# Six of eight batches routed inside the woven last recurrence, two after it, and the waits at the block's end moved

## The diff under test

EARLY goes from 5 to 6, so six batches are routed in the first block and two in the second. The single string for the last weave becomes one string for each engine. Stream `a` now has its first step after four steps of the recurrence instead of seven, and 11 steps instead of one are issued ahead of the recurrence's first scan; behind the last scans, GpSimd's string issues all steps of the recurrence's tail, which hold two reciprocal roots (`pow`), before its last seven steps of scatters. SyncE's waits for the landed x, scatter rows and shared outputs leave the end of the first block and stand in the second, ahead of the loads of the weights. In the second block, the load and statistics of its first batch are issued first, and the 16 stores of empty rows are split between the queues of SyncE and ScalarE.

```diff
-EARLY = 5
+EARLY = 6
-ORDER_END = "rrrrrrrarrrrrrarararararararararararararararararaarararararararararararararararararararararararararararara"
+ORDER_END = dict(
+    tensor="rrrrararaarararaararaararararararararararaarararararararararararararararararaararararararararararrararrararrararra",
+    vector="rrrrararaarararaararaararararararararararaarararararararararararararararararaararararararararararrararrararrararra",
+    gpsimd="rrrrararaarararaararaararararararararararaarararararararararararararararararaarararararararararrarrrrrrrrrraaaaaaa",
+    scalar="rrrrararaarararaararaararararararararararaarararararararararararararararararaararararararararararrararrararrararra",
+)
...
             def store(b):
                 sp.wait_ge(sem["x_final"], at(b, "x_final", 1))
-                sp.dma_start(rows(x3[bass.ds(b, 1)]), x_b[:]).then_inc(sem["x_out"], 16)
+                sp.dma_start(rows(x3[bass.ds(b, 1)]), x_b[:]).then_inc(x_stored, 16)
...
             store(B - 1)
-            sp.wait_ge(sem["x_out"], B * 16)
-            for par in range(2):
-                n = len(range(par, EARLY, 2))
-                sp.wait_ge(rows_out[par], 16 * NT * TOPK * n)
-                sp.wait_ge(e_y_out[par], 16 * n)
...
         @block.sync
         def _(sp):
+            def load_late_x(b):
+                if EARLY + b == B - 1:
+                    sp.wait_ge(x_stored, 16 * B)
+                sp.dma_start(x_tok[b], rows(x3[EARLY + b:EARLY + b + 1])).then_inc(x_in[b], 16)
+
+            if LATE > 1:
+                load_late_x(0)
             sp.dma_start(ident[:], t["c_ident"]).then_inc(loaded, 16)
...
-            for b in range(min(2, LATE)):
-                sp.dma_start(x_tok[b], rows(x3[EARLY + b:EARLY + b + 1])).then_inc(x_in[b], 16)
+            if LATE < 3:
+                load_late_x(LATE - 1)
+            else:
+                load_late_x(1)
...
+            sp.wait_ge(x_stored, 16 * B)
+            for par in range(2):
+                sp.wait_ge(rows_out[par], 16 * NT * TOPK * len(range(par, EARLY, 2)))
+                sp.wait_ge(y_stored[par], 16 * len(range(par, EARLY, 2)))
             load_weights(0)
             for b in range(LATE):
                 for n in weights_of(b):
                     load_weights(n)
             sp.wait_ge(list_ready, 1)
-            end = table_row(mybir.EngineType.SP, 3, slice(0, NE), N_ROWS - P)
-            for e in range(NE):
+            end = table_row(mybir.EngineType.SP, 3, slice(0, NE // 2), N_ROWS - P)
+            for e in range(NE // 2):
                 sp.dma_start(x_rows[bass.ds(end[e], P)], xs[:, GROUP - 1, :]).then_inc(rows_empty, 16)
...
         def _(ve):
             V = nc.vector
             own = Own(ve, own_done, 0)
+
+            def start_stats(b):
+
+                ve.wait_ge(x_in[b % 2], 16 * (b // 2 + 1))
...
+            start_stats(0)
             ve.wait_ge(loaded, 16 * N_LOAD)
...
             ve.wait_ge(const_ready, 2)
-            start_stats(0)
             weights_low(0)
             norm(0)
...
+            sc.wait_ge(list_ready, 1)
+            end = table_row(mybir.EngineType.Activation, 3, slice(NE // 2, NE), N_ROWS - P)
+            for e in range(NE // 2):
+                sc.dma_start(x_rows[bass.ds(end[e], P)], xs[:, GROUP - 1, :]).then_inc(rows_empty, 16)
```

More of the change, by code:

```diff
@@ L100, in weave, with batches_woven @@
     assert not steps["a"] and not steps["r"]
-def batches_woven(eng, order, attention_ffn, rwkv_head, rwkv_tail, expert_rows):
+def batches_woven(eng, order, order_end, attention_ffn, rwkv_head, rwkv_tail, expert_rows):
     weave(order, [(STEPS_A, attention_ffn(0))], [])
@@ L107, in batches_woven @@
         weave(order, [(STEPS_A, attention_ffn(b))], [(STEPS_HEAD, rwkv_head(b - 1)), (STEPS_TAIL, rwkv_tail(b - 1))])
-    weave(ORDER_END, [(STEPS_ROWS, expert_rows())], [(STEPS_HEAD, rwkv_head(B - 1)), (STEPS_TAIL, rwkv_tail(B - 1))])
+    weave(order_end, [(STEPS_ROWS, expert_rows())], [(STEPS_HEAD, rwkv_head(B - 1)), (STEPS_TAIL, rwkv_tail(B - 1))])
 def program(nc, t, out):
@@ L119, in program @@
         rows_out = [ctx.enter_context(nc.semaphore(f"rows_out{i}")) for i in range(2)]
-        mid_token_layers(nc, t, x3, x_rows, y_shared, before, rows_out)
-        expert_layer(nc, t, x3, x_rows, y_rows, y_shared, before, rows_out, out)
+        y_stored = [ctx.enter_context(nc.semaphore(f"y_stored{i}")) for i in range(2)]
+        x_stored = ctx.enter_context(nc.semaphore("x_stored"))
+        mid_token_layers(nc, t, x3, x_rows, y_shared, before, rows_out, y_stored, x_stored)
+        expert_layer(nc, t, x3, x_rows, y_rows, y_shared, before, rows_out, y_stored, x_stored, out)
 class Own:
@@ L143, in end, with mid_token_layers @@
         assert self.n == self.per, f"{self.n} links in a batch, not {self.per}"
-def mid_token_layers(nc, t, x3, x_rows, y_shared, before, rows_out):
+def mid_token_layers(nc, t, x3, x_rows, y_shared, before, rows_out, y_stored, x_stored):
     with ExitStack() as ctx:
@@ L152, in mid_token_layers @@
         bank = [score_banks[i // 2][:, i % 2, :] for i in range(4)] + [ctx.enter_context(nc.psum_tensor(f"bank{i}", [P, 512], F32)) for i in range(4, 8)]
-        sem = {n: ctx.enter_context(nc.semaphore(n)) for n in PER}
+        sem = {n: ctx.enter_context(nc.semaphore(n)) for n in PER if n != "x_out"}
         loaded = ctx.enter_context(nc.semaphore("loaded"))
@@ L163, in mid_token_layers @@
         e_x_in = [ctx.enter_context(nc.semaphore(f"e_x_in{i}")) for i in range(2)]
-        e_y_out = [ctx.enter_context(nc.semaphore(f"e_y_out{i}")) for i in range(2)]
         ident = sb("ident", [P, P])
@@ L369, in load_early_x @@
             def load_early_x(b):
-                sp.wait_ge(sem["x_out"], 16 * (b + 1))
+                sp.wait_ge(x_stored, 16 * (b + 1))
                 sp.dma_start(e_x[b % 2], rows(x3[b:b + 1])).then_inc(e_x_in[b % 2], 16)
@@ L374, in store_shared @@
                 sp.wait_ge(sem["fy_sb"], after("fy_sb", 2 * b + 2))
-                sp.dma_start(rows(y_shared[b:b + 1]), e_y[b % 2]).then_inc(e_y_out[b % 2], 16)
+                sp.dma_start(rows(y_shared[b:b + 1]), e_y[b % 2]).then_inc(y_stored[b % 2], 16)
             sp.wait_ge(sem["a_final"], B)
@@ L780, in expert_rows @@
                 yield from STEPS_ROWS[:8]
-            batches_woven(ve, ORDER["vector"], attention_ffn, rwkv_head, rwkv_tail, expert_rows)
+            batches_woven(ve, ORDER["vector"], ORDER_END["vector"], attention_ffn, rwkv_head, rwkv_tail, expert_rows)
         @block.gpsimd
@@ L861, in expert_rows @@
                         yield name
-            batches_woven(gp, ORDER["gpsimd"], attention_ffn, rwkv_head, rwkv_tail, expert_rows)
+            batches_woven(gp, ORDER["gpsimd"], ORDER_END["gpsimd"], attention_ffn, rwkv_head, rwkv_tail, expert_rows)
         @block.scalar
@@ L964, in rwkv_head @@
                 if not (isinstance(b, int) and b == 0):
-                    sc.wait_ge(sem["x_out"], at(b, "x_out", 0))
+                    sc.wait_ge(x_stored, at(b, "x_out", 0))
                 A(x_b[:], x_tok[:], ACT.Copy).then_inc(sem["x_kept"], 1)
@@ L1031, in expert_rows @@
                     if b >= 2:
-                        sc.wait_ge(e_y_out[b % 2], 16 * (b // 2))
+                        sc.wait_ge(y_stored[b % 2], 16 * (b // 2))
                     for j, src in enumerate((A0, A1)):
@@ L1037, in expert_rows @@
                 yield from STEPS_ROWS[:8]
-            batches_woven(sc, ORDER["scalar"], attention_ffn, rwkv_head, rwkv_tail, expert_rows)
+            batches_woven(sc, ORDER["scalar"], ORDER_END["scalar"], attention_ffn, rwkv_head, rwkv_tail, expert_rows)
         @block.tensor
@@ L1426, in expert_rows @@
                 yield from STEPS_ROWS[:8]
-            batches_woven(pe, ORDER["tensor"], attention_ffn, rwkv_head, rwkv_tail, expert_rows)
+            batches_woven(pe, ORDER["tensor"], ORDER_END["tensor"], attention_ffn, rwkv_head, rwkv_tail, expert_rows)
 PER2 = dict(
@@ L1437, with expert_layer @@
 PER4 = dict(y_odd=1, y_sum=1, y_mean=1, y_normed=1, x_final=1, x_out=16)
-def expert_layer(nc, t, x3, x_rows, y_rows, y_shared, before, rows_out, out):
+def expert_layer(nc, t, x3, x_rows, y_rows, y_shared, before, rows_out, y_stored, x_stored, out):
     with ExitStack() as ctx:
@@ L1634, in _ @@
             own = Own(ve, own_done, 0)
+            def start_stats(b):
+                ve.wait_ge(x_in[b % 2], 16 * (b // 2 + 1))
+                for i in range(NT):
+                    ins = V.bn_stats(st[:, i, :], x_tok[b][:, i, :])
+                own.link(ins, tick)
+                for i in range(NT):
+                    ins = V.bn_aggr(mv[:, i, :], st[:, i, :])
+                own.link(ins)
+                V.tensor_scalar(vare[:], mv[:, :, 1], EPS, None, ALU.add).then_inc(sem["var"], 1)
+            start_stats(0)
             ve.wait_ge(loaded, 16 * N_LOAD)
@@ L1650, in weights_low @@
```

## The program it belongs to

```python
x = x + layernorm(attention(layernorm(x)))      # local window plus latent tokens
x = x + layernorm(ffn_ternary(layernorm(x)))    # gelu, ternary weights
x = x + layernorm(rwkv6(layernorm(x)))          # recurrence over the tokens of a batch, 16 heads of 16
x = x + layernorm(experts(layernorm(x)))

def experts(xt):                                # xt: 4096 tokens x 256
    scores = sigmoid(xt @ gate_w.T)             # 16 experts
    _, idx = top_k(scores + gate_b, 4)
    w = scores[idx] / sum(scores[idx]) * 2.5
    y = sum over the 4 chosen experts e of w_e * (silu(xt @ w1_e.T) * (xt @ w3_e.T)) @ w2_e.T
    return y + shared_expert(xt)
```

## Baseline

| | |
|---|---|
| time, median of 3 | 2318.29 us (2310.95 to 2323.89) |
| the profiled execution's own time | 2312.28 us |
| its span | 2310.5 us |
| busy: TensorE, VectorE, ScalarE, GpSimd | 78%, 69%, 37%, 34% |
| mean granted clock of TensorE | 0.897 |
| last attention's output x_tok normalised for the recurrence | 1676 us |
| first and last scatter of the first block | 1741.1 and 1900.1 us |
| first load of the second block | 1907.9 us |
| first load of an expert's tile | 2009.5 us |

### Profiler output for the unedited kernel

The page is one execution under the profiler, slowest core; times in us unless marked ns, Lnnn a source line. Parts: engine busy times, 40 slices in busy tenths (PEclk is TensorE's granted clock), DMA queues, the critical chain, the costliest instruction groups (busy, mean ns, idle before and its releaser), DMA issues. The chain is left out here.

```text
span 2310.5 us, 32221 instructions
## 1 busy us (share of the span) xinstructions
PE 1813.4 (78%) x10530; PEld 1148.8 (50%) x10626; DVE 1583.8 (69%) x3257; ACT 851.7 (37%) x1804; POOL 785.7 (34%) x627
## 2 busy tenths in 40 slices
PE   0877897899799789979987997898666534499978
PEld 0554454555445445545544554554434324399963
DVE  3224598569659956965895696589569836477756
ACT  0253343335334323524442352434322113366632
POOL 0000043214304321430332143034218874566641
PEclk9788999989999989999998999999877665699989
DMA  4000000000000000000000000000012224676667
GB/s 135 0 1 10 0 2 3 18 1 1 10 11 1 1 20 1 1 10 11 1 1 19 1 1 10 11 1 1 11 36 96 88 95 146 214 228 187 180 209 275
DMA packets 82179, 118.20 MB, mean 51 GB/s; under 512 B 12681, under 2 KB 68813, under 8 KB 81872
## 3 DMA queue, kind: packets, MB, share of 16 engines
q1 hardware_dynamic: 68416, 79.67, 11.2%
q0 software_dynamic: 13056, 35.68, 4.1%
q10 hardware_dynamic: 528, 0.52, 0.1%
HBM read 66.66 MB, written 51.27 MB: 51 GB/s over the span
## 5 line engine op out<-in xcount | busy, mean ns | idle before, releaser
L652 DVE TENSOR_TENSOR_SCAN s_buf<-r_work,kvb 128x512 f32<-128x512 f32 x256 | 352.6, 1379 | 1.8 <-POOL p_buf L830 1.6
L830 POOL TENSOR_TENSOR p_buf<-s_buf,r_work 128x512 f32<-128x512 f32 x128 | 152.8, 1193 | 453.6 <-DVE s_buf L652 446.2
L906 ACT ACTIVATE probs<-bank_s,nmx 128x256 f32<-128x256 f32 (+1 forms) x512 | 186.6, 450 | 109.0 <-DVE nmx L515 107.9
L830 POOL TENSOR_TENSOR r_work<-s_buf,r_work 128x512 f32<-128x512 f32 x128 | 158.1, 1237 | 194.0 <-DVE s_buf L652 193.8
L795 POOL TENSOR_TENSOR rstd<-vare,mhalf 128x4 f32<-128x4 f32 x48 | 48.4, 1008 | 457.9 <-DVE vare L448 457.9
L924 ACT ACTIVATE pt<-bank_s 128x1024 f32<-128x1024 f32 (+1 forms) x128 | 117.5, 918 | 213.6 <-PE bank_s L1214 213.6
L641 DVE TENSOR_TENSOR kvb<-r_work,bank 128x512 f32<-128x512 f32 x256 | 174.5, 682 | 18.0 <-PE bank L1332 10.1
L1877 POOL DMA_INDIRECT y_rows<-w_in_ys,m_y_idx x144 | 141.7, 984 | 86.9 <-ACT w_in_ys L1958 49.9
L515 DVE TENSOR_REDUCE nmx<-bank_s 128x4 f32<-128x1024 f32 (+1 forms) x128 | 137.5, 1075 | 44.7 <-PE bank_s L1164 44.5
L1056 PE MATMUL bank_s<-wmask,ident_b 128*128 128x512 bf16 x340 | 104.7, 464 | 52.3 <-DVE vare L448 34.1
L1331 PE MATMUL bank<-v_hi,sel_v 128*128 128x512 f32 x256 | 128.6, 503 | 17.8 <-DVE kvb L641 11.1
(11 more groups left out here) (398 smaller groups left out, 4254.0 us busy)
## 6 DMA issues: line engine op xcount, KB each, us to landing
m_xs<-x_rows SPq DMA_DIRECT2D x146, 144.0 KB, 2.8
w_lo<-y_rows SPq DMA_DIRECT2D x4, 2048.0 KB, 19.9
w_hi<-y_rows SPq DMA_DIRECT2D x4, 2048.0 KB, 24.2
w_in_ys<-in_w SPq DMA_DIRECT2D x17, 256.0 KB, 4.1
x_new<-in_x SPq DMA_DIRECT2D x8, 512.0 KB, 3.8
x_after_rwkv<-x_b SPq DMA_DIRECT2D x8, 512.0 KB, 3.9
out<-m_x_all SPq DMA_DIRECT2D x8, 512.0 KB, 3.9
m_x_all<-x_after_rwkv SPq DMA_DIRECT2D x7, 512.0 KB, 4.4
```

The costliest lines, as they stand in the source:

```text
L652: V.tensor_tensor_scan(s_buf[:, n % 2, 1:S + 1], dec[:, n // HD, :], kvb[:, n % 2, :], 0.0, ALU.mult, ALU.add).then_inc(sem["state"], 1)
L830: G.tensor_tensor(p_slot(n), s_buf[:, n % 2, 0:S], rf[:, n // HD, :], ALU.mult).then_inc(sem["rs"], 1)
L906: ins = A(probs[:, n % 2, x, h * w:h * w + w], score_banks[n % 2][:, x, h * w:h * w + w], ACT.Exp, bias=nmx[:, n, 2 * x + h:2 * x + h + 1])
```

## Forecast, written ahead of the run

Bound by full VectorE and GpSimd in the scans, then GpSimd's scatters, then a serial chain routing late batches. -24 - 2 + 9 + 4 + 2 = -11 us from 2318 gives 2307, leaned to 2306 us, range 2293 to 2319.

## On the chip

The edit cost 0.77% of the run time.

| | before | after |
|---|---|---|
| time, median of 11 | 2317.69 us (2309.73 to 2323.89) | 2333.58 us (2323.87 to 2347.19) |
| the profiled execution's own time; span | 2312.28; 2310.5 us | 2330.33; 2328.5 us |

The ratio is 1.0077, 95% interval 1.0052 to 1.0103: the change makes the kernel about 16 us slower. Busy times did not tell of it: the first lines of the profile's page after, with the busy time of each engine, are within 10 us of those before on every engine (TensorE 1813.4, VectorE 1583.8 us before).

The account below looks back on a forecast made before the run.

Parts of the forecast that it names:

- the head of the recurrence: Projections ahead of the first scan: 11 expert-stream steps instead of one, put at 9 us on the path.
- the scans: Last recurrence's scans, VectorE and GpSimd nearly full: 4 us more where the first eight share GpSimd with scatters.
- the routing of the late batches: Second block's serial chain: one late batch fewer, weights given back, empty-row stores on two queues; together -24 us.
- the block's end: Between last scatter and first load: the wait for landed rows leaves, some 2 of 6 us less.
- the roots: Recurrence's tail on GpSimd: last root's chain gains 10.5 us, but 14 scatters of 1.26 us follow; +2 us.
- The strongest way to the other side: Head grows by 17 to 20 us, scans stay saturated, woven block ends 35 us later; about 2328 us; slower 0.13.

Follow-up runs that it names:

- the run whose scatters had ended 28 us ahead of the second root: Kernel after with EARLY back at 5, early start kept, one order for all engines, no expert steps in the tail; 2327.20 us, ratio 1.0033.

## Review

### Why the prediction was wrong

The prediction took the sixth batch for a gain of 11 us (2306 us, range 2293 to 2319) and gave a slowdown a chance of 0.13. Measured were 2333.58 us, a ratio of 1.0077 (1.0052 to 1.0103), outside the range and on the other side. In the profiled executions, from the root that starts the last recurrence ("root 0") to the end, it is 24.4 us more instead of 11 less. The terms miss by 18.6 us in the head of the recurrence (the projections up to the first scan), 6.1 in the scans, 6.6 in the routing of the late batches, 3.3 at the block's end and 1.2 at the roots.

**The main cause.** By stage, the head and the scans took 27.6 and 10.1 us more, and leaving out a late batch gave back only 17.4. Two choices in the order of issue cost the time: expert steps put ahead of the first scan, and scatters held back behind GpSimd's two last roots. With six batches kept and both undone (one expert step ahead of the first scan, the two roots back among the scatters), the kernel took 2315.69 us, ratio 0.9993 (0.9972 to 1.0013), no different from the kernel before. So the sixth batch by itself neither costs nor gains what can be measured. With the roots alone put back it took 2320.90 us, ratio 1.0009 (0.9989 to 1.0030), so they are the larger part: 0.0068 of the ratio, 16 us, of which the stages show 12.7 us from the first of the two roots to the last scatter (42.9 against 30.2 us). Against the kernel before, that stretch is only 3.2 us longer; the loss there is mostly a gain of 9.5 us that was not taken. With the late start alone it took 2329.75 us, ratio 1.0059 (1.0030 to 1.0089), about 4 us less than the change; the stages show 7.3 us. With the roots put back in both, the late start is worth 0.0016 of the ratio and 5.8 us in the stages. Both pairs point the same way, and in neither are the intervals apart. With five batches it is firmer: 2327.20 us with the early start and no expert steps in the tail, 2313.54 us in the old order, ratios 1.0033 (1.0014 to 1.0053) and 0.9995 (0.9973 to 1.0017). How much of the 4 to 7 us is real with six batches stays open.

**The head of the recurrence, the step that failed most.** The prediction counted 11 expert steps ahead of the first scan instead of one (by the strings it is 12 instead of one, so 11 more) and put them at 9 us, since VectorE idled 17 us there, and 4 us more for the scans. They were 27.6 and 10.1 us. It measured the room on the wrong engine and by the wrong measure. VectorE had the room: its busy time grew by 14.8 us, 1.3 us a step where the prediction took 1.7 (none of its rows gives a step's length), and it still idled for half of the head. But TensorE was the busiest engine in the projections (23.5 of 34.1 us) and was busy for 15.6 us more; and its idle time grew by 12.0 us, as two chains that hop between engines did not fill each other's gaps, each engine issuing them in one fixed order. The first projection came 21.1 instead of 7.2 us behind the root, held up by tokens of the other stream. The Trainium skill, page "Trainium Architecture — The Big Picture", section "Inside one NeuronCore", says that each engine has an instruction stream of its own and that engines synchronise only through semaphores; the trace agrees, as TensorE sat idle for 10.57 us on VectorE's result with projections behind it in its order.

ScalarE's changes of function add to the chain: five table loads of 1.28 us each run in the head instead of two. One of them stands ahead of the step that the last projections wait for. Before, it was done 1.5 us ahead of need; now ScalarE first waits for a step of the other stream, and the load lies directly on the path. The Trainium skill's page "ScalarE: Activation LUTs", section "What ACT_TABLE_LOAD costs", gives about 1283 ns for one, and the trace has 1283 ns. By the Trainium skill's figure of 2.66 us with the drain, the three more would be an estimated 8 us of ScalarE's time; here 1.31 us lie between the end of the instruction before such a load and the start of the one behind it (1712.02 to 1713.33), so the measured price decides, 3.9 us for the three. How much of that is on the path, no run takes apart.

The slower clock has a smaller part: two groups of eight projections took 5.20 and 5.37 us at a granted clock of 0.70 and 0.68, a mix of the two levels (1.2 and 2.4 GHz), where the same groups took 3.67 us at 1.00 (2.4 GHz) before and in the run with five batches and the early start. In that run and in the one with the roots alone put back, the head took 58.4 us. So about 3.3 of the 27.6 us belong to the clock of the one execution, and 24.3 to the order.

**The scans.** The 4 us were for the first eight scans, which now share GpSimd's time with scatters. The whole growth, 10.1 us, is busy time of VectorE, and most of it the same operations lasting longer, 8 us by an estimate from both traces: one of 128x4 elements took 1.24 us in mean instead of 0.56. Each of the 28 long ones overlaps one of GpSimd's multiplies for the scans and ends behind it. Before, GpSimd waited 35.3 us in this stretch for VectorE's scans, after only 2.2 us, as it is late with scatters. So the kind of the term was right, two engines in each other's way, and its size was not. That the late multiplies collide more is inferred from these rows; no run changed it alone. With the late start, where GpSimd waited 34.7 us again, the time above the usual length is back at some 29 us.

**The early start was not lost whole.** Moving the 11 steps back (nine in between the scans, two behind them) took the head from 61.7 to 34.2 us, but the scans grew from 141.0 to 155.5 us and the stretch behind them from 19.5 to 25.2 us. So of 27.5 us in the head, 20.2 came back elsewhere. The prediction's rule, that the scans are full and a step put there must be paid, held; its price did not. Against the kernel before, ten more steps between the scans cost 24.6 us, 2.5 us a step, and of that VectorE's own busy time is 11.8 us.

**The roots ahead of the scatters.** The prediction counted them as +2 us against before: 10.5 us gained for the second root, then 14 scatters of 1.26 us behind it. Measured were -9.4 and +12.6 us, so +3.2 us, and with five batches, where only this was changed, +2.1 us. The size against before was right. What the prediction did not weigh is the other choice: the new order leaves only 14 scatters for this stretch instead of 22, and left in line, 12 of them fit into the gap between the roots. They delay the second root by 2.7 us and end 2.6 us behind it, 30.2 us in all against 39.7 before, a gain of 9.5 us. Held back, they leave GpSimd idle for 10.9 us ahead of that root and then stand alone at the block's end, where everything waits for them. My own theory ahead of that run, that the roots ahead only move time, was wrong too: 12.7 us.

**What leaving out a late batch was worth.** Forecast were 24 us; measured were 17.4 us from the second block's first load to its first tile. Of two gaps between the batches, 21.1 and 22.9 us, one of 26.3 us is left; eight experts' weights instead of five or six now stand in it, which may be why it grew. The stretch from the last batch to the stores of empty rows grew from 18.6 to 21.3 us; and two queues brought the stores' stretch only from 10.7 to 9.0 us, as a queue now takes 5.43 us for 8 stores where it took 8.34 us for 16. With five batches the split brought nothing there (11.2 us).

**The moved waits.** They were to shorten the block's end by 2 of 6 us (by the trace before, 6.9 us lie between the end of the last scatter and the first load, 7.8 from its start). The gap from the start of the last scatter to the next load was 7.8 us with five batches, whether SyncE waited for the landed rows at the block's end or not. In the run whose scatters had ended 28 us ahead of the second root, the second block loaded 3.6 us after the last store was issued. So it is GpSimd's own last scatters that hold the block open, not SyncE's waits; what in them does was not taken apart.

The strongest way to the other side, as the prediction put it, named a woven block 35 us longer and 2328 us. The block's end, from root 0 to the second block's first load, came 41.8 us later (274.2 against 232.5 us), by the head and the scans for nearly all of it. That path was seen and priced, but given too small a chance: it took the head to grow by the full 17 to 20 us of its steps, and it grew by more.

### What to carry to other kernels

When work is woven into a stretch, look for room on every engine that the two chains pass, and for what each order makes the first chain wait for; an idle share of one engine is not room. Hold back filler work (here scatters) only as far as a critical operation really collides with it. Measured here: twelve 1.26 us scatters in the gap between two roots delayed the second by 2.7 us, and held behind it they cost 12.7 us; with 18 in the gap the delay was 10.5 us, and holding ten of them back cost 2 us. Price a batch moved between stages at both ends: with the order put right, this one made the second block 16.3 us shorter and the first 16.6 us longer.

### What was not expected of the hardware

- The gap between GpSimd's last scatter and the next block's first load was 7.8 us in all three kernels with five batches in which scatters end the block, and 9.1 us in all four with six. The 1.3 us are not explained.
- A VectorE instruction of 128x4 elements took 0.17 us alone and 1.68 us where a GpSimd multiply of 128x512 elements, 1.28 us long, started beside it.
- GpSimd's root of 128x64 elements took 10.58 us and one of 128x4 elements 1.04 us; while the large one runs, no scatter is issued.
